# New orders for a macaron block's three stages, and part of two routing batches moved from VectorE to GpSimd

### Which function is being tuned?

```python
x = queries                                             # 16 x 256 x 128: 4096 tokens of 128 features
x = x + 0.5 * ffn(layernorm(x))
x = x + attention(layernorm(x), keys, values)           # 512 keys, 16 heads of 8
x = x + 0.5 * ffn(layernorm(x))

def ffn(x):                                             # normalises again, for the gate only
    xn = layernorm(x) * ln_scale + ln_bias
    probs = softmax(xn @ gate_w.T)                      # 8 experts
    tk_probs, tk_idx = top_k(probs, 2)
    tk_probs = tk_probs / (sum(tk_probs) + EPS)
    out = swiglu(x, sWg, sWu, sWd)                      # the shared expert
    for e in range(8):
        out = out + w[:, e:e + 1] * swiglu(x, Wg[e], Wu[e], Wd[e])   # w: tk_probs, by expert
    return out

def attention(q, keys, values):
    q, k, v = relu(q @ Wq.T + bq), relu(keys @ Wk.T + bk), relu(values @ Wv.T + bv)
    return softmax(q_head @ k_head.T / sqrt(8)) @ v_head + q_before  # for every head
```

### What does the change do?

It does four things.

1. The first ffn's list. The routing's batches are interleaved otherwise: the spread (`BZ`) of batch 1 is put into batch 0's steps, and the key projections are separate events, KEY 0 behind batch 1, KEY 1 behind batch 2, the others behind batch 3. Table 0 is made behind `KW`. The paced scatters wait for other steps. The half steps stand behind tiles 1, 4, 7 and 10, and a_z's transpose, the first projection and the first maxima of the attention stand a tile later.
2. The attention. For batches 4 and 5 the variance (`VP`, 9 instructions) and the second half of the route (`RP`, 19 instructions) are on POOL. A reduction of 8 experts becomes three additions of halves, the reciprocal a power with the exponent -1. The places of the events move with that.
3. The second ffn's list. Half steps 12 to 15 stand behind tiles 9 and 15 instead of 1 and 3, table 3 beside tiles 4 to 6 and ahead of batch 8's second route half, and batch 8's scatters at tiles 9 to 12.
4. DVE's next variance and route wait for POOL's, where these share buffers.

```diff
@@ -287,12 +292,12 @@
         def tabulate_of(q, count):
             return [("TB", q)] * count
-        def with_halves(ph, k, G0, G1):
+        def with_halves(ph, k, G0, G1, behind):
             out = []
             for G in range(G0, G1):
                 out += tiles(G, G + 1)
-                if (G - G0) % 2 and k < HALVES:
+                if G - G0 in behind:
                     out += halves(ph, k, k + 2)
                     k += 2
             assert k == HALVES
...
@@ -304,19 +309,18 @@
         def turn_of(n, m):
             return [("ZT", 0, BATCHES[n][1][m])], [("LG", n, BATCHES[n][1][m])]
-        first += [("IDS",)] + turns(0) + spread_z(1) + sum(turn_of(1, 0), [])
+        (za, la), (zb, lb), z1 = turn_of(0, 0), turn_of(0, 1), spread_z(1)
+        first += [("IDS",)] + za + z1[:GT] + la + zb + z1[GT:] + lb + [("BD", 0, g) for g in BATCHES[0][1]] + turn_of(1, 0)[0]
         for n in range(FIRST_BATCHES):
-            first += route_of(n, R0)
+            first += route_of(n, R0) + [("EX", n)]
             if n + 1 < FIRST_BATCHES:
-                z, logit = turn_of(n + 1, 1)
-                first += z + [("EX", n)] + logit + [("POS", n)] + [("BD", 0, g) for g in BATCHES[n + 1][1]]
+                (_, la), (zb, lb) = turn_of(n + 1, 0), turn_of(n + 1, 1)
+                first += la + zb + [("POS", n)] + lb + route_of(n, R1) + [("BD", 0, g) for g in BATCHES[n + 1][1]]
             else:
-                first += [("EX", n), ("POS", n), ("KEYS",)]
-            first += spread_z(n + 2) if n + 2 < FIRST_BATCHES else []
-            first += route_of(n, R1)
-            first += scatters(0) if n == 0 else [("CNT", 0)] if n == 1 else tabulate_of(0, TB) if n == 2 else [("CNT", 1)]
-            first += sum(turn_of(n + 2, 0), []) if n + 2 < FIRST_BATCHES else []
-        first += [("KV",), ("KW", 0), ("KW", 1)] + scatters(1)
+                first += [("POS", n), ("KEY", 2), ("KEY", 3), ("KEYV",)] + route_of(n, R1)
+            first += scatters(0) if n == 0 else [("KEY", 0), ("CNT", 0)] if n == 1 else [("KEY", 1)] if n == 2 else [("CNT", 1)]
+            first += spread_z(n + 2) + turn_of(n + 2, 0)[0] if n + 2 < FIRST_BATCHES else []
+        first += [("KV",), ("KW", 0), ("KW", 1)] + tabulate_of(0, TB) + scatters(1)
         split = [("KS", 0), ("KS", 1), ("KS", 2)]
         sc, tb = scatters(2) + scatters(3), tabulate_of(1, TB)
         EARLY = 8
...
@@ -335,11 +339,11 @@
         early_m = maxima(0) + maxima(1)
         E = len(early_m)
         for G, evs in ((NT + 4, [("CB", 0)] + [("MOM", 0, t) for t in range(GT)]), (NT + 5, [("LN", 0)]), (NT + 6, [("CB", 1)]), (NT + 7, [("Z", 0)]),
-                       (NT + 9, [("YT", 0), ("CB", 2)]), (NT + 11, [("PROJ", 0), ("CB", 3)]), (NT + 13, early_m[:1]), (NT + 14, early_m[1:2]),
+                       (NT + 8, [("CB", 2)]), (NT + 10, [("YT", 0)]), (NT + 11, [("CB", 3)]), (NT + 12, [("PROJ", 0)]), (NT + 14, early_m[:2]),
                        (NT + 15, early_m[2:3] + [("PROJ", 1)]), (NT + 16, early_m[3:4]), (NT + 17, early_m[4:5]), (NT + 18, early_m[5:6]),
                        (NT + 19, early_m[6:])):
             beside["T", G] += evs
-        first += steps(with_halves(0, EARLY, 0, NT) + tiles(NT, 2 * NT), beside, ("H", 0, EARLY - 1)) + down(("T", 2 * NT - 1))
+        first += steps(with_halves(0, EARLY, 0, NT, (1, 4, 7, 10)) + tiles(NT, 2 * NT), beside, ("H", 0, EARLY - 1)) + down(("T", 2 * NT - 1))
         AV_LAG, M_LEAD = 2, 6
         AT = {"LN": 2, "RECIP": 3, "Z": 3, "YT": 5, "POST": 7}
...
@@ -371,12 +375,25 @@
             return k + {0: 1, 1: 0, 2: 0, 3: 2}[k % KB]
-        late = []
+        def lay(k, evs, per):
+            evs = list(evs)
+            while evs:
+                count = per if quiet(k) == k else per // 2
+                at_end[k] += evs[:count]
+                del evs[:count]
+                k += 1
+            return k - 1
+        late, routed = [], 0
         for n in range(FIRST_BATCHES, len(BATCHES) - 1):
             groups = BATCHES[n][1]
             for g in groups:
                 k = fill(behind_m, 4 * (posted[g] + 5), moments(1, [g])) // 4
-            k = quiet(fill(behind_m, 4 * k, variance_of(n)) // 4 + 1)
+            if n in POOL_BATCHES:
+                k = quiet(lay(quiet(k + 1), [("VP", n)] * LN_VAR_POOL, 5) + 1)
+            else:
+                k = quiet(fill(behind_m, 4 * k, variance_of(n)) // 4 + 1)
             if n == len(BATCHES) - 2:
                 break
             at_end[k].append(("BR", n))
...
@@ -386,9 +403,13 @@
                 k = fill(behind_s, 2 * k, spread_z(n)[m * GT:(m + 1) * GT]) // 2
                 at_end[k].append(("ZT", 1, g))
                 at_end[k + 1] += [("BD", 1, g), ("LG", n, g)]
-            k = fill(behind_m, 4 * (k + 3), route_of(n, R0)) // 4 + 1
+            k = fill(behind_m, 4 * max(k + 3, routed + 2), route_of(n, R0)) // 4 + 1
             at_end[k] += [("EX", n), ("POS", n)]
-            k = fill(behind_m, 4 * (k + 2), route_of(n, R1)) // 4
+            if n in POOL_BATCHES:
+                k = lay(k + 2, [("RP", n)] * RP1, 3)
+            else:
+                k = fill(behind_m, 4 * (k + 2), route_of(n, R1)) // 4
+            routed = k
             if n + 1 == FIRST_OF[3]:
                 at_end[k].append(("CNT", 2))
                 fill(behind_m, 4 * (k + 1), tabulate_of(2, TB))
...
@@ -449,12 +470,12 @@
         beside = {("T", G): [] for G in range(2 * NT, 4 * NT)}
         sc_n = scatters(n)
         for at, evs in ((0, [("ZT", 1, NG - 1)] + sc[5:6]), (1, [("LG", n, NG - 1), ("BD", 1, NG - 1)] + sc[6:7]), (2, route_of(n, 8) + sc[7:8]),
-                        (3, route_of(n, R0 - 8) + [("EX", n)]), (4, [("POS", n), ("CNT", 3)]), (5, r_n[:6]), (6, r_n[6:] + tb[:3]), (7, tb[3:7] + sc_n[0:1]),
-                        (8, tb[7:11] + sc_n[1:2]), (9, tb[11:] + sc_n[2:3]), (10, sc_n[3:4])):
+                        (3, route_of(n, R0 - 8) + [("EX", n)]), (4, [("CNT", 3), ("POS", n)] + tb[:5]), (5, tb[5:10]), (6, tb[10:] + r_n[:2]), (7, r_n[2:7]), (8, r_n[7:]),
+                        (9, sc_n[0:1]), (10, sc_n[1:2]), (11, sc_n[2:3]), (12, sc_n[3:4])):
             beside["T", 2 * NT + at] += evs
         for g in range(PG):
             beside["T", 3 * NT + 8 + 2 * g] += [("CF", g)]
-        second += steps(with_halves(1, 12, 2 * NT, 3 * NT) + tiles(3 * NT, 4 * NT), beside, ("H", 1, 11)) + down(("T", 4 * NT - 1))
+        second += steps(with_halves(1, 12, 2 * NT, 3 * NT, (9, 15)) + tiles(3 * NT, 4 * NT), beside, ("H", 1, 11)) + down(("T", 4 * NT - 1))
         second += [("CF", g) for g in range(PG, NG)]
         events = first + attention + second
...
@@ -479,9 +500,10 @@
...
-        paced = dict(zip((e for e in first[:first.index(("GU", ("T", 0)))] if e[0] == "SC" and e[2]), in_step))
+        before_tiles = first[:first.index(("GU", ("T", 0)))]
+        in_step = [("LG", 1, 3), None, ("LG", 2, 4), ("POS", 1), ("LG", 2, 5), ("LG", 3, 6), ("POS", 2), ("LG", 3, 7), ("KEY", 1), None, ("POS", 3),
+                   ("KEY", 3), ("CNT", 1)] + [("GU", what) for what in halves(0, 0, EARLY)]
...
@@ -1069,6 +1095,8 @@
...
+                if n - 1 in POOL_BATCHES:
+                    dve.wait_ge(var_step, n * LN_VAR)
                 tt(total, mean_e, mean_o, ALU.add).then_inc(var_step, 1)
...
@@ -1113,6 +1141,8 @@
...
+                if n - 1 in POOL_BATCHES:
+                    dve.wait_ge(rt_step, n * RT)
                 if n == 0:
...
+            tt, ts = nc.gpsimd.tensor_tensor, nc.gpsimd.tensor_scalar
+            def variance(n):
...
+                pool.wait_ge(stat_done, tiles_before(n + 1))
+                pool.wait_ge(var_step, n * LN_VAR)
+                tt(total, mean_e, mean_o, ALU.add).then_inc(var_step, 1)
+                yield
+                tt(apart, mean_e, mean_o, ALU.subtract).then_inc(var_step, 1)
+                yield
+                tt(m2, m2_e, m2_o, ALU.add).then_inc(var_step, 1)
...
+            def route(n):
...
+                def folded(to, of):
+                    part(tt(x4, of[:, :, 0:4], of[:, :, 4:8], ALU.add))
+                    yield
+                    after_part()
+                    part(tt(x2, x4[:, :, 0:2], x4[:, :, 2:4], ALU.add))
+                    yield
+                    after_part()
+                    done(tt(to, x2[:, :, 0], x2[:, :, 1], ALU.add))
+                    yield
+                pool.wait_ge(rt_step, n * RT + 15)
+                pool.wait_ge(exp_done, 2 * n + 2)
+                yield from folded(r_sum[:, 0:bt], r_p[:, 0:bt])
+                after(16)
+                part(ts(r_3[:, 0:bt], r_sum[:, 0:bt], TOPK_EPS, None, ALU.mult))
+                yield
+                after_part()
+                done(tt(r_3[:, 0:bt], r_3[:, 0:bt], r_e2[:, 0:bt], ALU.add))
+                yield
+                after(17)
+                done(ts(r_4[:, 0:bt], r_3[:, 0:bt], 1.0, None, ALU.add))
+                yield
+                after(18)
```

(13 more changed lines are left out.)

111 lines of the change are left out of this document (87 added, 24 removed).

### What did one profiled run look like?

How to read it: one execution, slowest core, us unless ns; L and a number is a source line. 1 busy time by engine, 2 the same in 40 slices (tenths; PEclk the granted TensorE clock), 3 DMA queues, 4 the chain that set the end, 5 groups by cost and what they waited for, 6 DMA issues and landing times.

```text
span 886.2 us, 17247 instructions
## 1 busy us (share of the span) xinstructions
PE 731.3 (83%) x5089; PEld 461.0 (52%) x5089; DVE 593.3 (67%) x1300; ACT 530.3 (60%) x892; POOL 478.9 (54%) x618
## 2 busy tenths in 40 slices
PE   3558999998977888888888887888888989599991
PEld 2535778898842333333333233333323568489991
DVE  6556445465658898989799884996990645535662
ACT  4533334454535888788978886876888444245550
POOL 8458566778743435341614665147344174657772
PEclk9999999999977999999999997996999999889996
DMA  7421323244230000000000110001021032223644
GB/s 229 125 68 57 96 86 89 86 116 135 61 106 1 8 9 19 8 19 3 20 9 21 34 33 15 8 21 34 20 63 33 18 97 59 77 84 82 184 124 150
DMA packets 71760, 55.57 MB, mean 63 GB/s; under 512 B 14516, under 2 KB 64965, under 8 KB 71670
## 3 DMA queue, kind: packets, MB, share of 16 engines
q1 hardware_dynamic: 59766, 35.04, 14.4%
q0 software_dynamic: 9216, 17.86, 5.9%
q10 hardware_dynamic: 2688, 1.57, 0.6%
HBM read 29.36 MB, written 24.79 MB: 61 GB/s over the span
## 4 chain that ended last, share of the span: by engine, by line
PE 47%; POOL 13%; DVE 12%; ACT 12%; issue 11%; DMA 3%; SPq 2%; POOLq 0%; ACTq 0%; DVEq 0%
PE psum L872 11%; POOL result_rows L1430 8%; DVE neg_max L1332 8%; PE psum L819 8%; ACT probs L970 8%; PE psum L802 4%; PE psum L758 4%; PE psum L839 4%; PE psum L768 4%; PE psum L691 2%; PE psum L794 2%; POOL slot_rows L1424 2%; PE psum L754 2%; PE psum L764 2%; ACT zrow L908 2%
## 5 line engine op out<-in xcount | busy, mean ns | idle before, releaser
L1332 DVE TENSOR_REDUCE neg_max<-psum 128x1 f32<-128x512 f32 x512 | 335.5, 684 | 64.8 <-PE psum L839 56.6
L970 ACT ACTIVATE probs<-psum 128x1024 f32<-128x1024 f32 x256 | 255.5, 1025 | 68.1 <-PE psum L819 64.0
L1286 DVE TENSOR_TENSOR work<-work,psum 128x512 f32<-128x512 f32 x112 | 76.7, 685 | 154.4 <-PE psum L768 74.5
L1424 POOL DMA_INDIRECT slot_rows<-zrow,slot x128 | 129.4, 1011 | 58.4 <-issue 38.3
L839 PE MATMUL psum<-k_stack,q_parts 32*128 32x512 f32 x504 | 131.6, 516 | 32.4 <-DVE neg_max L1332 31.6
L819 PE MATMUL psum<-q_full,k_stack 32*128 32x512 f32 x512 | 126.3, 499 | 27.9 <-ACT probs L970 22.0
L872 PE MATMUL psum<-probs,v_pad 128*32 128x512 f32 x1024 | 142.0, 627 | 0.3
L819 PEld LDWEIGHTS psum<-q_full,k_stack 32*128 32x128 f32 x512 | 49.0, 188 | 166.1 <-ACT probs L970 102.5
L945 ACT ACTIVATE work<-psum 128x512 f32<-128x512 f32 x112 | 66.8, 597 | 69.8 <-PE psum L758 44.6
L1430 POOL DMA_INDIRECT result_rows<-yrow,zslot x80 | 81.6, 1020 | 47.4 <-issue 24.1
L1430 POOL DMA_INDIRECT result_rows<-yrow,probs x80 | 81.2, 1015 | 38.0 <-issue 25.2
(11 more groups left out here) (180 smaller groups left out, 947.3 us busy)
## 6 DMA issues: line engine op xcount, KB each, us to landing
zrow<-result_rows SPq DMA_DIRECT2D x28, 256.0 KB, 3.8
zslot<-slot_rows SPq DMA_DIRECT2D x80, 72.0 KB
probs<-slot_rows SPq DMA_DIRECT2D x80, 72.0 KB
slot_rows<-padrow SPq DMA_DIRECT2D x34, 72.0 KB, 1.6
x<-in_x SPq DMA_DIRECT2D x8, 256.0 KB, 4.0
slot_rows<-zrow,slot POOLq DMA_INDIRECT x128, 2.3
acc<-acc SPq DMA_DIRECT2D x64, 32.0 KB
acc<-recip SPq DMA_DIRECT2D x32, 64.0 KB
```

The lines of the kernel that those rows point to most:

```text
L970: nc.scalar.activation(probs[:, k % PRING, 2 * jp:2 * jp + 2, :], psum[:, b:b + 2, :], ACT.Exp, scale=float(DH) ** -0.5).then_inc(s_freed, 1)
L1286: tt(h[:, k % 2, :], silu[:, k % 2, :], bank(U_BANK[k % 2]), ALU.mult).then_inc(h_ready, 1)
L1332: reduce(neg_max[:, u % 2, qt, j:j + 1], bank(b), AX.X, ALU.max, negate=True).then_inc(m_freed, 1)
L1424: nc.gpsimd.indirect_dma_start(d["zd"], bass.IndirectOffsetOnAxis(ap=slot[:, k, tau:tau + 1], axis=0), zrow[:, k, tau, :], None).then_inc( ...
```

### How fast was the old version?

| what | value |
|---|---|
| median of 3 runs (lowest, highest) | 889.31 us (888.8, 891.03) |
| the profiled execution | 888.04 us |
| span of its trace, first to last instruction | 886.2 us |
| mean granted TensorE clock, share of full speed | 0.948 |
| busy: PE / DVE / ACT / POOL | 731.3 / 593.3 / 530.3 / 478.9 us |
| the same, share of the span | 83% / 67% / 60% / 54% |

### What happened to the run time?

New time over old: 0.9734, so faster.

| | median us (lowest, highest) | executions | ratio to before, 95% interval |
|---|---|---|---|
| before, beside the first measurement | 889.05 (886.39, 891.03) | 4 | |
| the changed kernel | 870.0 (862.57, 876.98) | 4 | 0.9734 (0.9677 to 0.979) |
| the changed kernel once more (run after_again) | 864.47 (861.24, 870.32) | 6 | 0.973 (0.9692 to 0.9769) |

The ratio of the first measurement leaves out its two slow executions (875.94 and 876.98 us) and takes in a fifth at 868.96 us: the three that count average 865.2 us, and before 888.9. The forecast was 859, in a range from 846 to 874. The change is faster by 2.7%, some 24 us (0.027 x 889), of the 29.5 that the sum had.

The account below looks back on a forecast made before the run. No engine bounds the kernel everywhere; TensorE holds 47% of the chain, so its five long idle places were followed. The terms -5.5 - 3.7 - 0.3 - 4 - 16 = -29.5 us lead from the median 889.31 to 859, range 846 to 874.

Parts of the forecast that it names:

- The first routing: Before the first tile: table 0 behind KW frees batch 3's route, ACT's wait for table 0 takes part back; -5.5 us.
- Half steps of pass 0: First ffn: with three tiles between pairs POOL does not go idle, so the stall from tile 12 goes; -3.7 us.
- The stall at a_z: TensorE's 3.62 us wait for POOL's a_z is mostly covered, but the stall moves to the first maxima; -0.3 us.
- The attention: Batch 6's rstd leaves the scatters -5.5, DVE relief -1, q_parts +1.5, later shift at the end +1; -4 us.
- the 1.5 for q_parts: Group 7's unit: 5.1 us of new POOL work ahead of q_parts against 3.01 of cover delays q_parts, a_z and TensorE; +1.5 us.
- The second ffn: Earlier table 3 and later half steps remove TensorE's 12.24 us wait at tile 12 and 3.6 after it; -16 us.
- Rival 3: Second ffn: the stall at tile 12 is only halved, by a late table or TensorE arriving early; 867 us, chance 0.13.
- Rival 1: Attention: POOL becomes the holder, small operations at 1.0 us instead of 0.3, plus slow matmuls; +16, 875 us, chance 0.12.
- Rival 6: Attention: slower than before, POOL's new operations hold q_parts in eight units; some 895 us, chance 0.03.
- Rival 4: Attention: batch 6's rstd stands behind POOL's new operations instead of the scatters, the 5.5 us stay; 865 us, chance 0.10.
- Rival 2: First phase: ACT's wait for table 0, with slow matmuls behind it, leaves only -3 of -9.5; 866 us, chance 0.12.
- rival 5: Better than forecast: no ACT wait in the first phase and DVE's relief in full; 847 us, chance 0.05.

Follow-up runs that it names:

- tn_double: The changed kernel with a second t_n buffer, so ACT's copy of the second count no longer waits for table 0: 862.06 us median, ratio 0.9674.
- old_halves: The changed kernel with the first ffn's half steps after tiles 1, 3, 5, 7 as before: 869.66 us median, ratio 0.9791 to the kernel before.
- attention_only: The kernel before with only batches 4 and 5's variance and second route half on POOL, both ffns old: 885.0 us median, ratio 0.9973.
- lists_only: The changed kernel with both ffns' new orders but the old attention, nothing new on POOL: 870.0 us median, ratio 0.9778 to the kernel before.
- halves2_only: The kernel before with only half steps 12 to 15 moved after tiles 9 and 15, table 3 where it was: 886.36 us median, ratio 0.9961.
- table_only: The kernel before with only table 3 beside tiles 4 to 6 and batch 8's scatters at tiles 9 to 12: 886.0 us median, ratio 0.9959.

### Why was the prediction right, point by point?

**The first routing** (-5.5, measured -5.7). Right, with its mechanism: table 0 out of batch 3's way, and the wait for table 0 at ACT's count copy that takes half of it back. tn_double shows the other half, 4.6. That the sum is so close is partly luck. The last up of the half steps ahead of the first tile starts at 85.91 before and at 81.70 in after_again, 4.2 earlier and not 5.5; the other 1.5 are a shorter wait ahead of the first gate, since the slots are there in time. The prediction had read that wait as one for the weight copies and let it move along.

**Half steps of pass 0** (-3.7; 3.2 at tile 20, 1.9 at the first max_stage, from old_halves). Right in what gives the gain and nearly in size; that POOL's lag is the reason isn't shown by a named wait. A part is given back behind tile 20; which wait takes it isn't shown.

**The stall at a_z** (-0.3). The wait went, but not to the first maxima, as I had it: in after_again TensorE waits 2.58 at 213.48 for yT, which stands behind the two more transfers on POOL. The tile interval there is 7.3, as it was 7.2 before at a_z. The two terms together are -4.0, the stage measured -3.1.

```profile
213.48 0.51 PE L681 MATMUL psum<-yT,wq_hi 128*128 128x512 f32 x1 [2.58 <-POOL yT L1659]
```

**The attention** (-4, measured -5.5 with its end). Right in size: the slow units go, -6.6 in that stage, and attention_only (-6.5 there) against lists_only (0) shows that it is this part. How much it is worth is less sure, 3 to 7 us in the stage by all profiles and 2.4 (0 to 4.8) by the executions of attention_only. The sum had no term for the clock, which makes much of the difference in these units (0.69 before, 1.00 after in the slowest). And that it is batch 6's deviations, now ahead of the scatters, is argued from ACT's wait of 2.73 that is 0.43 now: no run moves them alone. DVE's relief and the 1.5 for q_parts weren't measured alone either; TensorE's wait for a_z of 0.76 suggests that the latter was about half of what I took. The cost at the end was 0.9 at ACT and +1.4 in the stage. Of the signs that I had named, the one on the units missed: one takes 14.66, not 12 to 13.

**POOL's prices.** I took 0.35 for 128x64 (0.32 measured) and 0.3 for the small ones with the wait (0.28, as from 589.60 to 589.88 in after_again). By the rule of the Trainium skill ("GPSIMD Engine Reference", section 4.1 Engine selection) these would take about twice DVE's time. The trace doesn't have it for these sizes: 0.32 against 0.20 is 1.6 times, and one of 128x8 takes 0.20 to 0.21 on POOL and 0.16 to 0.18 on DVE in after_again. The operations are slower on POOL and the stage is shorter all the same. Most of them stand where POOL waits anyway; in the dearest unit of group 7 that wait is used up (none ahead of q_parts at 580.44, 0.45 at 592.67).

**The second ffn** (-16, measured -12.2). The step that failed is "the 12.24 goes, and the time after it". Most went, but I counted no new losses, and there are two. The slots of tile 12 come some 2.4 us later than I had put them, 41.7 and 41.6 us after the first tile instead of 39.2: the pads start 2.2 us after the table in the first profile (1.5 in after_again) because SP stands at other tiles' loads, and they and the loads behind them take a little longer. And at tile 4 TensorE now waits for DVE's chosen_sum and for ACT, and in after_again the matmuls behind run slowly, at a granted clock of 0.50: tiles 4 and 5 take 5.0 and 4.6 us instead of 2.9, some 3.8 us, which is the size of the miss. In the first profile they take 4.9 and 3.0, TensorE is at tile 12 sooner, and waits 1.61 there instead of 0.28: the one loss hides the other.

```profile
721.82 0.23 PE L737 MATMUL psum<-chosen_sum,ones_b 128*128 128x8 bf16 x3 [0.47 <-DVE chosen_sum L1192]
...
723.06 0.18 PE L722 MATMUL psum<-chosen,before 128*128 128x32 bf16 x1 [1.01 <-ACT zslot_T L1058]
```

ACT stands at batch 8's exponentials there, with two table loads of 1.28 around them. The new place of the count is not the cause: halves2_only, with the positions still ahead of the count, has the same wait (1.30) and 4.9 us at tile 4, and table_only, with the new place and the old half steps, has no wait there and 4.0 us, as before. Before, the half steps behind tile 3 covered it. Timeline of PE in halves2_only, of ACT in after_again:

```profile
735.56 0.22 PE L737 MATMUL psum<-chosen_sum,ones_b 128*128 128x8 bf16 x3 [1.30 <-ACT zslot_T L1058]
```

```profile
720.76 1.28 ACT L971 ACT_TABLE_LOAD   x1
```

The total error was 2.7 us in the profile: 29.5 against 26.8. This term missed by 3.8 and the first two stages by 0.7, while the attention gave 1.5 more than forecast and the end 0.3.

**The rivals.** Rival 3 (the stall only halved) came true in its smallest form, a wait of 0.28 to 1.61. Rivals 1 and 6 didn't occur: POOL's operations cost what the rows said. Rival 4 didn't, as the slow units went. Rival 2 didn't either, though the wait that it rests on is there, and with it rival 5 falls. The time alone couldn't have said so: some 865 us are what rivals 2, 3 and 4 would give (866, 867, 865), and further from 859; it is the stages that tell.

What stays open is which execution keeps the low clock at the start of the attention. Kernels with the old first list had 41.5 to 43.3 us from the first to the 4th max_stage in five profiles, those with the new one 41.5 to 43.4 in seven and 49.7 in two. That the new list makes it likelier isn't shown. The same holds for the low stretch near the end of the attention, in two of the eight profiles with the new attention.

### What carries over to other kernels?

When an operation is moved later on one engine, look for every wait on its semaphore, also those that guard a buffer against being overwritten: before, they were long satisfied and show no idle time in the profile. A stall that is made of a late producer and an early consumer may need both edits; each alone can lose its gain to the rest of the wait and to slow matmuls behind it. Work that is moved away from a place may have covered a wait there, as the half steps behind tile 3 did. And small elementwise work can be well placed on an engine that waits anyway, even if it is slower there, as long as nothing that is waited for stands right behind it.

### What did the runs show of the hardware that I had not expected?

TensorE can stay at the lower level while it is busy 26.53 of 27 us (0.53 granted, windows above), and in another execution of the same program it is back at full speed in that stretch; the stage from first to 4th max_stage takes 49.7 or 41.5 us. In the two profiled executions (875.94 and 861.24) this stage and the one from the 22nd to the 32nd max_stage hold 12.5 of the 14.7 us of difference, so that a single profile can hide a gain of 6 us, as the first one did here for the attention.

The same happens near the end of the attention: in tn_double TensorE is at 0.50 from 605 to 635, busy 28.08 of 30 us, the first profile of the changed kernel has a stretch of that kind, and the six others with the new attention have 1.00 there.

On POOL, a power of 128x8 takes 1.63 to 1.69 and one of 128x4 1.01 to 1.05 (1.25 once), while products and sums of two inputs take about 0.20 for 128x8 and for 128x4.
